# Graph attention with layernorm on 8 cores: from three groups of tiles to four, and another order of the TensorE work ahead of the sums

**Profiler page.** How to read it: one execution, slowest core, us unless ns; L and a number is a source line. 1 busy time by engine, 2 the same in 40 slices (tenths; PEclk the granted TensorE clock), 3 DMA queues, 4 the chain that set the end, 5 groups by cost and what they waited for, 6 DMA issues and landing times.

```text
span 72.2 us, 767 instructions; the slowest of 8 cores (69.1 to 72.2 us)
## 1 busy us (share of the span) xinstructions
PE 60.5 (84%) x197; PEld 20.7 (29%) x197; DVE 50.6 (70%) x125; ACT 38.5 (53%) x82; POOL 21.0 (29%) x28
## 2 busy tenths in 40 slices
PE   3999983799986999999999999999999999972000
PEld 1252402233014323332244533431234322302000
DVE  3007988987000899997999992199999999407970
ACT  0600000480006057789979902988999798820830
POOL 4030790000000005651643460006666666000000
PEclk9999999955555558999999999999999999999955
DMA  0689999999999999996000000000000000000002
GB/s 0 137 193 215 181 182 147 154 161 167 182 198 170 172 184 143 172 172 127 14 9 0 0 0 0 0 5 0 0 0 0 0 0 0 0 0 0 0 0 73
DMA packets 2035, 5.70 MB, mean 79 GB/s; under 512 B 304, under 2 KB 688, under 8 KB 1904
## 3 DMA queue, kind: packets, MB, share of 16 engines
q0 software_dynamic: 1008, 4.19, 35.2%
q1 hardware_dynamic: 944, 1.34, 8.3%
q10 hardware_dynamic: 80, 0.13, 0.8%
HBM read 9.73 MB, written 0.13 MB: 137 GB/s over the span
## 4 chain that ended last, share of the span: by engine, by line
PE 61%; DVE 14%; DMA 10%; ACT 6%; issue 3%; SPq 2%; DVEq 0%; ACTq 0%
PE numer L645 34%; PE absent L600 13%; DMA ent<-ent_rows 10%; PE turned L559 5%; PE s1p L665 3%; ACT prob L517 2%; ACT thermo L465 2%; DVE s L295 2%; DVE ent_wa L290 2%; SPq L248 1%; PE lev L612 1%; PE numer L554 1%; ACT reached L471 1%; DVE z L334 1%; DVE m_row L315 1%
## 5 line engine op out<-in xcount | busy, mean ns | idle before, releaser
L645 PE MATMUL numer<-prob,ent 128*65 128x512 f32 x64 | 30.0, 599 | 0.2
L272 POOL TENSOR_TENSOR m_wall<-m_row,wall 128x512 bf16<-128x512 bf16 x14 | 16.2, 1156 | 34.4 <-DVE m_wall L323 34.4
L517 ACT ACTIVATE prob<-z,s_bias 128x512 f32<-128x512 f32 x32 | 22.2, 716 | 5.2 <-DVE z L334 5.1
L334 DVE SCALAR_TENSOR_TENSOR z<-s1p,s_kink,m_wall 128x512 f32<-128x512 f32 x32 | 22.6, 742 | 0.2
L465 ACT ACTIVATE thermo<-steps_row,s_next 128x128 bf16<-128x128 bf16 x20 | 6.9, 389 | 10.5 <-DVE s_next L375 10.5
L645 PEld LDWEIGHTS numer<-prob,ent 128*65 128x65 f32 x64 | 7.9, 136 | 14.9 <-ACT prob L517 8.9
L600 PE MATMUL absent<-wall,thermo 128*128 128x512 bf16 x32 | 10.3, 459 | 0.0
L315 DVE SCALAR_TENSOR_TENSOR m_row<-low_row,low_width,top 128x512 bf16<-128x512 f32 x3 | 2.2, 748 | 9.2 <-ACT low_row L478 9.2
L559 PE MATMUL turned<-ent,ones 128*128 128x512 f32 x8 | 7.4, 1079 | 0.0
L323 DVE TENSOR_TENSOR m_wall<-m_row,wall 128x512 bf16<-128x512 bf16 (+1 forms) x16 | 7.2, 450 | 0.1
L471 ACT ACTIVATE reached<-absent,reach_col 128x512 bf16<-128x512 f32 x3 | 2.1, 687 | 9.1 <-PE absent L600 9.1
(11 more groups left out here) (84 smaller groups left out, 39.3 us busy)
## 6 DMA issues: line engine op xcount, KB each, us to landing
adj<-adj_t POOLq DMA_DIRECT2D x6, 512.0 KB, 13.6
adj<-adj_t POOLq DMA_DIRECT2D x1, 1024.0 KB, 20.4
ent<-ent_rows SPq DMA_DIRECT2D x2, 325.0 KB, 6.1
ent<-ent_rows SPq DMA_DIRECT2D x1, 260.0 KB, 4.4
ent<-ent_rows SPq DMA_DIRECT2D x1, 130.0 KB, 7.1
xt<-x_t ACTq DMA_DIRECT2D x1, 128.0 KB, 4.2
xr<-x_rows SPq DMA_DIRECT2D x1, 128.0 KB, 9.1
out<-y_out SPq DMA_DIRECT2D x1, 128.0 KB, 1.7
```

The costliest lines, as they stand in the source:

```text
L272: nc.gpsimd.tensor_tensor(m_wall[:, t % YR, :], m_row[:, GROUP_OF[t] % 2, :], tile_of(wall, t), ALU.add).then_inc(m_wall_by_pool, 1)
L334: nc.vector.scalar_tensor_tensor(out=z[:, t % ZR, :], in0=s1p[:, :], scalar=s2_kink[:, t:t + 1], in1=m_wall[:, t % YR, :], op0=ALU.max, op ...
L517: nc.scalar.activation(prob[:, t, :], z[:, t % ZR, :], ACT.Exp, bias=s2_bias[:, t:t + 1]).then_inc(prob_made, 1)
L645: mm = nc.tensor.matmul(numer[g % 2][0:FE, :], ent[:, t, :], prob[:, t, :], start=t == START[g], stop=t == START[g + 1] - 1)
```

**Old kernel.**

| | before |
|---|---|
| median of 3 | 74.17 us (73.99 to 74.44) |
| profiled execution | 74.19 us |
| its span, slowest core (6) | 72.2 us |
| spans of the 8 cores | 69.1 to 72.2 us |
| PE busy | 60.5 us (84%) |
| DVE busy | 50.6 us (70%) |
| ACT busy | 38.5 us (53%) |
| POOL busy | 21.0 us (29%) |

**Computes.**

```python
Wh = item_embs @ W                      # item_embs = x (4096 x 64)
We = entity_embs @ W                    # 4096 x 64
scores = (Wh @ a1)[:, None] + (We @ a2)[None, :]
e = jnp.where(scores > 0, scores, 0.2 * scores)
e = jnp.where(adj > 0, e, -9e15)        # adj: 4096 x 4096, int32, each 1 with a chance of 0.0005
attention = jax.nn.softmax(e, axis=1)
h = jax.nn.elu(attention @ entity_embs + item_embs)
x = layernorm(x + h)                    # over the 64 features, eps 1e-5
```

**Modification.** Four groups of 4, 4, 8 and 16 tiles take the place of 8, 8, 16. All four `add_entities` products stand ahead of the spread of the largest s2 (two of them stood behind the first level row). The product that gives the s1 row (`s1p`) stands right behind the one into `top`, ahead of the counts (it stood between the counts of loads 0 and 1). The first level row needs four tiles counted, not eight; the second group's counts and level row stand ahead of the loop over tiles. The last counts stand at slots 8, 9 and 10 (they stood at 9, 11 and 13), and the last level row at 11 (14).

```diff
-GROUPS = (8, 8, 16)
+GROUPS = (4, 4, 8, 16)
 LOADS = (4, 4, 4, 4, 8, 4, 4)
 WALL_SLOT = (-1, -1, 0, 2, 8, 10, 12)
-LEVEL_SLOT = (0, 4, 14)
-COLS_SLOT = (0, 7, 16)
-REACH_SLOT = (-1, 0, 10)
+COUNT_SLOT = (-1, -1, 1, 3, 8, 9, 10)
+LEVEL_SLOT = (-1, -1, 4, 11)
+COLS_SLOT = (-1, 3, 7, 16)
+REACH_SLOT = (-1, -1, 0, 9)
-LEVELS_SLOT = (0, 1, 2, 3, 4, 5, 5, 6, 7, 8, 9, 9)
-REACHED_SLOT = (-1, 3, 12)
-LOW_SLOT = (-1, 4, 13)
-RESCALE_SLOT = (-1, 7, 16)
-COPY_SLOT = (10, 18)
-TURN_SLOT = (13, 21)
-SCALE_SLOT = (-1, 14, 26)
-TAKE_SLOT = (-1, 24)
+LEVELS_SLOT = (0, 1, 2, 3, 3, 4, 5, 5, 6, 7, 7, 8)
+REACHED_SLOT = (-1, -1, 3, 12)
+LOW_SLOT = (-1, 0, 4, 13)
+RESCALE_SLOT = (-1, 2, 9, 16)
+COPY_SLOT = (6, 14, 20)
+TURN_SLOT = (8, 15, 22)
+SCALE_SLOT = (-1, 11, 19, 26)
+TAKE_SLOT = (-1, 18, 24)
-WARM = (5, 3, 2, 2, 2)
+WARM = (5, 3, 2, 3)
@@ def gat_layernorm
-    def count_slot(v):
-        return WALL_SLOT[v] + 1
@@ vector
             build_walls(1)
+            total_reach(1)
             ...
-                        if v in LAST_LOAD[1:]:
+                        if v in LAST_LOAD[2:]:
                             total_reach(LAST_LOAD.index(v))
@@ scalar
             find_reached(0)
             make_low(0)
+            find_reached(1)
@@ tensor
             warm(WARM[1])
-            add_entities(0)
-            add_entities(1)
-            warm(WARM[2])
+            for n in range(NE):
+                add_entities(n)
             ...
             nc.tensor.matmul(top[:, :], wa_col[:, 0:1].to_broadcast([F, P]), xt[:, :], start=True, stop=False, skip_group_check=True)
+            nc.tensor.matmul(s1p[:, :], wa_col[:, 0:1].to_broadcast([F, P]), xt[:, :], start=True, stop=True).then_inc(s1p_mm, 1)
             ...
             count_all(0)
+            warm(WARM[2])
+            count_levels(0)
             warm(WARM[3])
-            count_levels(0)
-            nc.tensor.matmul(s1p[:, :], wa_col[:, 0:1].to_broadcast([F, P]), xt[:, :], start=True, stop=True).then_inc(s1p_mm, 1)
+            level_row(0)
+            count_all(1)
             count_levels(1)
-            level_row(0)
-            add_entities(2)
-            add_entities(3)
+            level_row(1)
             for t in range(TILES + LAG):
                 ...
-                    if count_slot(v) == t and WALL_SLOT[v] >= 0:
+                    if COUNT_SLOT[v] == t:
                         count_levels(v)
-                for g in range(1, G):
+                for g in range(2, G):
                     if t == REACH_SLOT[g]:
                         count_all(g)
```

**Estimate beforehand.** A serial chain through half-clock TensorE was taken to bound the opening, and nearly full VectorE, ScalarE and TensorE the loop. Terms -3.2 - 0.3 + 1.8 - 1.3 = -3.0 us gave 71.2 us, between 69.2 and 73.6 us.

**Effect.** The kernel now needs 3.0% less time.

| | before | after |
|---|---|---|
| median | 74.29 us (73.99 to 74.44, 4 runs) | 71.85 us (71.81 to 71.91, 4 runs) |
| ratio | | 0.970, 95% interval 0.965 to 0.975 |
| spans of the 8 cores, profiled execution | 69.1 to 72.2 us | 68.7 to 70.0 us |
| `lev` (spread of the largest s2) starts to first `prob` starts | 12.07 to 26.04 us: 13.97 us (core 6) | 11.93 to 20.19 us: 8.26 us (core 0; 8.26 to 8.35 on all) |
| first `prob` starts to the copy of the last sums starts | 26.04 to 64.51 us: 38.47 us (core 6; 38.0 to 38.1 on the other seven) | 20.19 to 60.78 us: 40.59 us (core 0; 40.2 to 41.7 on all) |

What follows compares the result with a forecast made beforehand.

Steps and rivals of the forecast that it cites:

- Two removed operations and a shorter wait make the first tile 3.2 us earlier: Opening: s1 product and second load's counts leave the chain (3.8 us), 0.6 us of warm matmuls remain; 3.2 us saved.
- The clock: the step that failed: Opening: entity and s1 products fill TensorE's idle gaps, so half clock may come later; up to 2 us, counted as 0.3.
- The price of the fourth group: Loop: an added group costs extra operations on ScalarE, VectorE and TensorE; 1.8 us charged.
- the start moves the end: Loop: VectorE, ScalarE and TensorE are nearly full, so an earlier start was to bring an earlier end.
- the prediction's estimate was 1.4: Loop: the fourth group's rows, columns and turns on TensorE, about 1.4 us.
- Counts further ahead give back 1.3 us: Last group boundary: earlier counts recover about 1.3 us of ScalarE's 3.21 us and VectorE's 2.81 us waits.
- The way to the other side: Early counts wait for late walls, three boundaries stall full engines; whole 3.2 us lost, 74.8 us; slower had chance 0.10.

**Why the prediction was right in time and direction, and wrong in its reason.**

**The main cause.** The kernel is 2.4 us faster because TensorE keeps its full clock (2.4 GHz, a granted clock of 1.00) through the whole opening on all eight cores. Before, every core fell to half (1.2 GHz, 0.50) at about 12 to 14 us, and six of the eight stayed there to 24 us or later. With the old groups and slots, the entity and s1 products ahead as in the change, and the idle stretches of the opening filled by warm matmuls so that the clock held, the kernel took 71.86 us; the change took 71.85 us; before it was 74.29 us. With the new groups and the entity products put back, the clock fell and the kernel took 73.74 us. So the clock accounts for the whole gain, and the new groups by themselves for none of it that is clear of noise (ratio 0.997, 0.994 to 1.000).

**Two removed operations and a shorter wait make the first tile 3.2 us earlier: right as far as it goes, but not what is gained.** The prediction priced the s1 product and four counts at their half-clock durations, 2.00 and 1.83 us, and charged 0.6 us for three warm matmuls ahead of the level row; these ended 0.19 us before `reached` did and cost nothing. The way from the spread of the largest s2 to the first `prob` fell by 5.7 us, from 13.97 to 8.26 us. With the old order and the clock held it was 10.98 us. So 3.0 us are the clock, and 2.7 us the shorter path, priced at full clock.

**The clock: the step that failed.** The prediction saw TensorE idle from 11 to 12 us and at half clock by 15 us, said that the entity products fill such gaps and that up to 2 us could come of it, and then counted 0.3 us. It was worth 3.0 us of path. The traces before held the answer on one core: core 5 was at full clock again by 18 us, and its way from the spread to the first `prob` was 12.17 us where the six that stayed low had 13.96 to 13.99 us. The prediction's rows are of the slowest core alone. The Trainium skill has the mechanism, in "TensorE: Matmul & The Clock Gate", section "HAM oscillation — how this bites in real kernels": idle gaps of TensorE between stretches of work throw it back to the low clock, and the remedy is an order that keeps it occupied. The trace agrees in kind: the busy 0.95 of 4 us with the entity products moved alone had a fall to 0.50 behind it, and the stretches filled with warm matmuls had none. But the waits of the section's example are longer than the 1.6 to 2.6 us behind which the clock fell in the kernel before, so here the measurement decides.

**Why the regrouping is needed even so.** The entity products alone, put ahead with the old groups, gave 74.50 us, no gain: they had kept TensorE busy behind the first level row, and without them the clock fell there, at 22 to 24 us. With four tiles in the first group the counts and the level row of the second fill that place; with the old groups, ten warm matmuls there and the other gaps filled did as well (71.86 us). The gain belongs to the pair; neither the entity products alone (74.50 us; 73.76 us with the s1 product ahead as well) nor the groups and the s1 product without them (73.74 us) have it.

**The price of the fourth group: 1.8 us forecast, mis-sized, and an earlier start does not move the end by as much.** From the first `prob` to the last sums took 38.1 us on core 0 before and takes 40.6 us now, so 2.5 us are lost in the loop, where the prediction had a net 0.5 us (1.8 less 1.3). With the last counts at their old slots the loop took 42.6 us on that core, 4.5 us more than before: that is what the grouping costs when nothing is brought forward. The prediction held that the engines in the loop are nearly full, so that the start moves the end; but the 2.7 us shorter path is lost again in this loop. TensorE over the whole loop of core 1, first of the changed kernel, then of the old groups with the clock held (window, its length, busy and matmuls, granted clock, DMA share, GB/s):

```profile
19.77:60.45 40.68, 37.95 (x150) 1.00 0.35 59
```

```profile
22.66:60.67 38.01, 37.07 (x138) 1.00 0.30 50
```

The loop is 2.7 us longer on this core: 0.9 us are more work for TensorE (the prediction's estimate was 1.4), and 1.8 us more idle time, 2.7 us against 0.9. The waits of TensorE in the changed kernel's loop on this core (engine, line, releaser, us in total, times, longest) name the makers of the tiles:

```profile
PE absent L600 <- DVE wall L301: 1.1, 2, 0.7
PE lev L634 <- DVE m_row L313: 0.7, 1, 0.7
PE numer L645 <- ACT prob L517: 0.6, 2, 0.4
PE lev L612 <- ACT reached L470: 0.3, 1, 0.3
```

With the old groups and the clock held, the only such wait of TensorE on core 1 was 1.1 us for a wall. VectorE for its part gained 1.8 us at the last boundary (it waits 1.05 us for `low_row` instead of 2.8) and stands still for 1.93 us ahead of the turned sums of the third group, a wait that no core had before and that the forecast had no term for. On core 2, whose span was 69.9 us, the early start also ran into the adjacency's loads, which came no sooner than before:

```profile
DVE wall L301 <- DMA adj<-adj_t: 1.2, 1, 1.2
```

VectorE had such a wait on five cores, and the loop's length goes with it: 40.2 to 40.3 us on the three cores without one, 40.4 to 40.7 us on the four with 0.15 to 0.46 us, 41.7 us on core 2. How the rest of the loss divides between the other waits and the operations of the fourth group was not isolated, as they lie on several engines at once.

**Counts further ahead give back 1.3 us: right in kind, too small.** Putting them back made the kernel 2.0 us slower, and VectorE's wait at the last boundary went from 1.05 to 3.40 us.

**The way to the other side.** Forecast as the strongest one was that the early counts would make TensorE wait for walls, and that the whole gain would be lost (74.8 us). Such waits came, but short ones: on core 7 TensorE stood still 0.66 us for the wall of the third load and 0.48 us for that of the fifth, and not at all for the last two, whose walls are the ones built late. The count of the third load stands no earlier than before: the old groups with the clock held waited 1.1 us there.

**The sum.** The forecast was -3.2 (path) -0.3 (clock) +1.8 (group) -1.3 (counts) = -3.0 us. Measured: -2.7 (path) -3.0 (clock) +2.5 (group less counts) = -3.2 us from the spread to the last sums on core 0, and -2.4 us in the time, which goes by the slowest core. One of the two slowest now, core 7 (70.0 us), pays for the entity products ahead of the spread: the largest s2 was ready at 12.30 us, and the spread had to let them end (start us, us, then the operation):

```profile
8.06 5.49 PE L559 MATMUL turned<-ent,ones 128*128 128x512 f32 x6 [0.52 <-DMA ent<-ent_rows]
...
13.35 0.31 PE L572 MATMUL lev<-ident_bf,end 128*128 128x128 bf16 x1
```

That is 1.05 us which the sum did not have. Too little clock and too cheap a group cancelled, which is luck, and so 71.2 us came near 71.85 us.

**What to carry to other kernels.**

Read the granted clock of every core, not of the slowest alone, before pricing operations: where it is at half, ask first what the engine waited for just before it fell, since a few matmuls without use in that gap (0.22 us each here) can be worth as much as a reordering. Check the next gap too, since work moved into one leaves another empty; and as the slowest of eight cores sets the time, a filler in one gap that holds the clock on some of the cores gains almost nothing (74.09 us), while fillers in every gap, with the entity and s1 products moved ahead, held it on all and gained everything (71.86 us). A path shortened ahead of a loop that runs at the rate of its suppliers is worth less than its length: 2.7 us of it here came to nothing.

**What was not expected of the hardware.**

- In the kernel before the clock fell on all eight cores behind idle stretches of TensorE of only 1.6 to 2.6 us, with work on both sides of them, and the matmuls behind them did not bring it back at once: on core 6 the granted clock was 0.50 from 16 to 26 us, with TensorE busy for 11.05 of the 12 us from 14 us on.
- The length of one gap does not decide it alone. With seven more warm matmuls the cores with 0, 0.46 and 0.51 us of idle time ahead of `lev` held the clock and those with 0.79 to 1.30 us did not; with the entity products alone ahead, a core with 0.30 us fell, and one with 0.73 us held.
- The clock scales what one expects of it: of the chain of work that ended last, four bf16 counts of 512 columns took 0.86 us at full clock (core 0 of the changed kernel) and 1.71 to 1.83 us at half (core 6 before). The Trainium skill, "TensorE: Matmul & The Clock Gate", section "Wait — 56ns, not 53.3ns?", gives 215.7 and 426.7 ns from one such matmul to the next, which makes an estimate of 0.86 and 1.71 us for four: the trace agrees.
